# A graph-attention layer on one core: one projection stream, adjacency a tile ahead, and a last stage with its products on VectorE

**Trace summary.** How to read it: one execution, slowest core, us unless ns; L and a number is a source line. 1 busy time by engine, 2 the same in 40 slices (tenths; PEclk the granted TensorE clock), 3 DMA queues, 4 the chain that set the end, 5 groups by cost and what they waited for, 6 DMA issues and landing times.

```text
span 565.1 us, 15420 instructions
## 1 busy us (share of the span) xinstructions
PE 520.7 (92%) x6843; PEld 465.8 (82%) x6843; DVE 503.2 (89%) x773; ACT 424.6 (75%) x421; POOL 47.9 (8%) x64
## 2 busy tenths in 40 slices
PE   4998899567999999999999999999999999899992
PEld 3886787467999999999999999999999999544440
DVE  4667578999869998999999999999999879989997
ACT  1466576998969889999999999999996966132230
POOL 4000000000000000000000000000000000545543
PEclk9799999698999999999999999999999999999997
DMA  7987450102011020110201102101012030013433
GB/s 265 414 307 262 146 173 8 77 1 77 10 67 51 28 77 2 77 77 2 75 12 68 77 2 77 61 17 77 2 77 77 2 133 2 1 57 120 131 123 130
DMA packets 13619, 48.61 MB, mean 86 GB/s; under 512 B 1712, under 2 KB 2736, under 8 KB 9584
## 3 DMA queue, kind: packets, MB, share of 16 engines
q1 hardware_dynamic: 13264, 47.58, 23.3%
q10 hardware_dynamic: 288, 0.03, 0.0%
HBM read 43.29 MB, written 4.33 MB: 84 GB/s over the span
## 4 chain that ended last, share of the span: by engine, by line
PE 57%; DVE 21%; ACT 16%; issue 5%; DMA 1%; POOLq 0%; POOL 0%; SPq 0%; DVEq 0%; ACTq 0%
PE sums L353 30%; PE bank L365 15%; ACT tring L510 10%; PE sums L287 7%; DVE tring L704 3%; DVE Vp L763 2%; ACT tring L437 2%; DVE tring L690 2%; DVE Vp L771 2%; DVE adj L598 2%; DVE Vp L767 2%; ACT low L499 1%; DVE Vp L778 1%; PE sums L271 1%; PE sums L415 1%
## 5 line engine op out<-in xcount | busy, mean ns | idle before, releaser
L510 ACT ACTIVATE tring<-abc,ab 128x2048 int8<-128x2048 f32 x157 | 305.5, 2023 | 0.0
L353 PE MATMUL sums<-Vp,tring 128*128 128x132 f16 x4096 | 245.5, 223 | 12.6 <-DVE tring L704 5.4
L353 PEld LDWEIGHTS sums<-Vp,tring 128*128 128x128 fp8e4 x4096 | 240.7, 99 | 15.4 <-issue 9.5
L704 DVE TENSOR_TENSOR tring<-adj,tring 128x512 uint32<-128x512 uint32 x256 | 167.3, 687 | 9.9 <-ACT tring L510 9.5
L365 PE MATMUL bank<-Vp,adj 128*128 128x132 f16 x2048 | 127.7, 222 | 4.6 <-ACT acc L484 3.9
L365 PEld LDWEIGHTS bank<-Vp,adj 128*128 128x128 fp8e4 x2048 | 123.4, 97 | 5.5 <-issue 4.3
L690 DVE TENSOR_SCALAR tring<-abc,ab 128x2048 int8<-128x2048 f32 x99 | 126.9, 1282 | 0.0
L287 PE MATMUL sums<-Vp,abc 128*128 128x272 f32 (+2 forms) x288 | 69.7, 397 | 2.4 <-DMA Vp<-in_L_gnn_W_seq_dram 1.7
L287 PEld LDWEIGHTS sums<-Vp,abc 128*128 128x128 f32 x288 | 54.8, 204 | 12.8 <-issue 2.1
L415 PE MATMUL sums<-abc,Vp 128*128 128x512 f32 x128 | 58.5, 601 | 2.4 <-ACT Vp L542 2.4
L545 ACT ACTIVATE Vp<-Vp 128x512 f32<-128x512 f32 x16 | 10.1, 631 | 51.5 <-DVE Vp L763 51.5
(11 more groups left out here) (72 smaller groups left out, 309.3 us busy)
## 6 DMA issues: line engine op xcount, KB each, us to landing
Vp<-in_adj_dram SPq DMA_DIRECT2D x16, 1024.0 KB, 5.5
abc<-a_rows SPq DMA_DIRECT2D x15, 1024.0 KB, 4.7
abc<-in_x_dram SPq DMA_DIRECT2D x16, 256.0 KB, 6.6
Vp<-in_x_dram SPq DMA_DIRECT2D x16, 256.0 KB, 2.9
out_dram<-Vp SPq DMA_DIRECT2D x16, 256.0 KB, 2.1
Vp<-in_L_gnn_W_seq_dram SPq DMA_DIRECT2D x4, 256.0 KB, 6.7
abc<-in_L_gnn_W_out_dram SPq DMA_DIRECT2D x1, 1024.0 KB, 6.4
Vp<-in_L_gnn_b_out_dram SPq DMA_DIRECT2D x1, 256.0 KB, 6.6
```

The source lines that it names most:

```text
L353: mm = pe.matmul(bank[b][:, c * 2 * VW:(c + 1) * 2 * VW], slot(jt)[:, it * P:(it + 1) * P].bitcast(F8), Vp[:, h, jt, :, :], start=(jt == 0 ...
L510: act.activation(slot(jt), row(h), ACT.Sign, bias=ab[:, jt, H + h:H + h + 1], scale=-1.0).then_inc(u_ready, 1)
L704: dve.tensor_tensor(words, adj8[:, jt, :].bitcast(U32), words, ALU.bitwise_and).then_inc(t_ready, 1)
```

**Starting point.**

| what | value |
|---|---|
| time, median of 3 runs | 564.62 us |
| the profiled execution's own time; its span in the profile | 566.93 us; 565.1 us |
| TensorE, VectorE, ScalarE, GpSimd busy | 520.7, 503.2, 424.6, 47.9 us |
| projections, line 287, busy | 69.7 us |
| output products, line 415, busy | 58.5 us |
| Exp in the last stage, line 545, x16 | 631 ns each |
| head products on GpSimd, line 813, x16 | 1487 ns each |
| cast of an adjacency tile, line 437, x16 | 1913 ns each |

**Task.**

```python
seq = (x @ W_seq).reshape(N, H, DH)
score1 = einsum('nhd,d->hn', seq, a1); score2 = einsum('nhd,d->hn', seq, a2)
scores = leaky_relu(score1[:, :, None] + score2[:, None, :], 0.2)
scores = scores + (1.0 - adj)[None] * -65500.0
hidden = einsum('hij,jhd->ihd', softmax(scores), seq).reshape(N, 512)
out = layernorm(x + elu(hidden @ W_out + b_out))
```

**Patch.** The first projection is made in one piece, with the folded columns. a1 and a2 come as one row and are spread over the partitions by a TensorE product instead of a broadcasting load. Adjacency tile t is turned right after projection t, its cast runs one tile ahead. The scores are turned and spread in four parts among the last projections. Exponentials and scales are made for head 0 first and for the others during head 0. In the last stage the head products go from GpSimd to VectorE, the minimum of z and 0 on VectorE becomes a Relu of -z on ScalarE, followed by Exp with scale -1, and the normalised output is written one tile later than its sum instead of two.

```diff
-TURNS = ((), (), (0,), (1,), (2,), (3,), (4, 5), (6, 7)) + tuple((t,) for t in range(8, NT))
...
-ADJ_SUMS_AT = 6
+ADJ_SUMS_AT = (None, 2) + (6,) * (H - 2)
...
-        turned_a = (bank[0], bank[1], bank[2], bank[4])
+        turned_a = (bank[0], bank[0], bank[1], bank[4])
+        spread_a = (bank[2], bank[0], bank[1], bank[4])
...
+            for r, a in enumerate((a1, a2)):
+                sp.dma_start(a12_row[:, r * DH:(r + 1) * DH], a.rearrange("(o d) -> o d", o=1)).then_inc(a12_loaded, 16)
...
-            def project(t, columns=slice(0, WC)):
-
+            def project(t):
                 r = t % 2
-                if columns.start == 0:
...
+                pe.wait_ge(x_copied, t + 1)
+                if t >= 2:
+                    pe.wait_ge(seq_copied, t - 1)
                 for k in range(KT):
-                    if t == 0 and columns.start == 0:
-                        pe.wait_ge(w_loaded[k], 16)
-                    if t == 0 and columns.start > 0:
+                    if t == 0:
                         pe.wait_ge(wa_ready, 2 * k + 2)
                     for s in range(2):
-                        mm = pe.matmul(bank[2 + 2 * s + r][:, columns], xT[:, r, k * P:(k + 1) * P], Wx[:, k, s, columns],
...
+                        mm = pe.matmul(bank[2 + 2 * s + r][:, 0:WC], xT[:, r, k * P:(k + 1) * P], Wx[:, k, s, :],
+                                       start=(k == 0), stop=(k == KT - 1))
+                mm.then_inc(seq_made, 1)
...
+            pe.wait_ge(ones_set, 1)
+            pe.wait_ge(a12_loaded, 32)
+            pe.matmul(bank[5][:, 0:2 * DH], ones[0:1, :], a12_row, start=True, stop=True).then_inc(a12_spread, 1)
             turn_x(0)
-            project(0, slice(0, half))
...
+            for t in range(NT - 2):
                 turn_x(t + 1)
                 project(t)
-                for it in TURNS[t]:
-                    turn_adj(it)
+                turn_adj(t)
+            turn_x(NT - 1)
+            pe.wait_ge(x_copied, NT - 1)
+            turn_a(range(0, 4))
+            project(NT - 2)
+            turn_adj(NT - 2)
+            turn_adj(NT - 1)
+            pe.wait_ge(a_copied, 1)
+            turn_a(range(4, 8))
             pe.wait_ge(x_copied, NT)
-            pe.wait_ge(ab_copied, NT // 2)
-            turn_a(range(0, NT // 2))
+            turn_a(range(8, 12))
             project(NT - 1)
+            def spread_row0(c):
+                pe.wait_ge(a_copied, c + 1)
+                pe.matmul(spread_a[c], ones[0:1, :], aT[0:1, c * 512:(c + 1) * 512], start=True, stop=True).then_inc(row0_spread, 1)
             pe.wait_ge(seq_copied, NT - 1)
-            turn_a(range(NT // 2, NT - 1))
-            turn_adj(NT - 1)
+            spread_row0(0)
+            turn_a(range(12, 15))
             pe.wait_ge(ab_copied, NT)
-            turn_a(range(NT - 1, NT))
...
+            turn_a(range(15, NT))
+            spread_row0(1)
             pe.wait_ge(mx_ready, 1)
             pe.wait_ge(adj_ready[0], NT // 2)
             pe.transpose(bank[6][0:2 * H, 0:P], mx, idf).then_inc(mx_turned, 1)
-            spread_row0(1)
+            spread_row0(2)
             pe.wait_ge(diag_ready, 1)
             pe.matmul(bank[6][:, 0:2 * H], ones[0:2 * H, :], diag[0:2 * H, :], start=True, stop=True).then_inc(mx_spread, 1)
-            spread_row0(2)
             spread_row0(3)
...
-            act.dma_start(a12[:, 0:DH], a1.rearrange("(o d) -> o d", o=1).partition_broadcast(P)).then_inc(a12_loaded, 16)
-            act.dma_start(a12[:, DH:2 * DH], a2.rearrange("(o d) -> o d", o=1).partition_broadcast(P)).then_inc(a12_loaded, 16)
...
-            copy_x(0)
...
             def copy_a(c):
                 act.wait_ge(a_turned, c + 1)
                 act.copy(aT[:, c * 512:(c + 1) * 512], turned_a[c][0:H, :]).then_inc(a_copied, 1)
-            for c in range(4):
-                copy_a(c)
             def copy_row0(c):
                 act.wait_ge(row0_spread, c + 1)
-                act.copy(row(0)[:, c * 512:(c + 1) * 512], turned_a[c]).then_inc(row0_copied, 1)
-
+                act.copy(row(0)[:, c * 512:(c + 1) * 512], spread_a[c]).then_inc(row0_copied, 1)
+            copy_x(0)
+            cast_adj(0)
+            for t in range(NT - 1):
+                copy_x(t + 1)
+                if t == NT - 2:
+                    copy_a(0)
+                cast_adj(t + 1)
+                if t % 2 == 0 and t > 0:
+                    copy_adj(t - 1)
+            copy_a(1)
+            copy_a(2)
             copy_adj(NT - 1)
             copy_row0(0)
+            copy_a(3)
             copy_row0(1)
-            act.wait_ge(e_in, 1)
...
             copy_row0(2)
             copy_row0(3)
+            for n, heads in enumerate((slice(0, 1), slice(1, H))):
+                act.wait_ge(e_in, n + 1)
+                act.activation(E[:, :, 1, heads], E[:, :, 0, heads], ACT.Exp, scale=-SLOPE).then_inc(e_out, 1)
+                act.wait_ge(e_out, 2 * n + 1)
+                act.activation(E[:, :, 0, heads], E[:, :, 0, heads], ACT.Exp, scale=-1.0).then_inc(e_out, 1)
...
-                    act.wait_ge(zmin_ready, i)
-                    act.activation(et[:, (i - 1) % 2, :], et[:, (i - 1) % 2, :], ACT.Exp).then_inc(e_ready, 1)
+                    q = (i - 1) % 2
+                    act.wait_ge(z_ready, i)
+                    if i >= 3:
+                        act.wait_ge(elu_ready, i - 2)
+                    act.activation(et[:, q, :], zt[:, q, :], ACT.Relu, scale=-1.0).then_inc(zneg_ready, 1)
+                    act.wait_ge(zneg_ready, i)
+                    act.activation(et[:, q, :], et[:, q, :], ACT.Exp, scale=-1.0).then_inc(e_ready, 1)
...
+            dve.memset(ones, 1.0).then_inc(ones_set, 1)
+            dve.wait_ge(a12_spread, 1)
+            dve.tensor_copy(a12, bank[5][:, 0:2 * DH]).then_inc(a12_copied, 1)
+            dve.wait_ge(a12_copied, 1)
...
+            fix_adj(0)
             for t in range(NT):
-                fix_adj(t)
...
+                if t + 1 < NT:
+                    fix_adj(t + 1)
+                if t % 2 == 1:
+                    copy_adj(t - 1)
                 copy_ab(t)
...
-            dve.tensor_tensor(E[:, :, 0, :], ab[:, :, H:2 * H], Mrow, ALU.add).then_inc(e_in, 1)
+            for heads in (slice(0, 1), slice(1, H)):
+                dve.tensor_tensor(E[:, :, 0, heads], ab[:, :, H:2 * H][:, :, heads], Mrow[:, :, heads], ALU.add).then_inc(e_in, 1)
...
+            def scale_factors(n, heads):
+                dve.wait_ge(e_out, 2 * n + 2)
+                for s in range(2):
+                    dve.scalar_tensor_tensor(out=Es[:, :, s, heads], in0=E[:, :, s, heads], scalar=LO[s],
+                                             in1=vinv[:, heads].unsqueeze(1).to_broadcast([P, NT, heads.stop - heads.start]),
+                                             op0=ALU.mult, op1=ALU.mult).then_inc(e_scaled, 1)
+            scale_factors(0, slice(0, 1))
...
+                        scale_factors(1, slice(1, H))
+                        dve.wait_ge(e_scaled, 4)
+                        dve.wait_ge(scales_set, 2)
...
+            def hidden(i):
+                if i >= HID:
+                    dve.wait_ge(h_turned, i - HID + 1)
+                dve.tensor_tensor(hid[:, i % HID, :].rearrange("p (h d) -> p h d", h=H), seq[:, i, :, 0:DH],
+                                  rden[:, i, :].unsqueeze(2).to_broadcast([P, H, DH]), ALU.mult).then_inc(hid_ready, 1)
...
+                dve.wait_ge(rden_ready, 1 + part)
+                if part == 0:
+                    for i in range(ITB):
+                        hidden(i)
             dve.wait_ge(bout_loaded, 16)
-            for i in range(NT + 2):
+            for i in range(NT + 1):
                 r, q = i % 2, (i - 1) % 2
                 if i < NT:
                     dve.wait_ge(z_made, i + 1)
                     dve.tensor_tensor(zt[:, r, :], bank[r], bout, ALU.add).then_inc(z_ready, 1)
-                if 1 <= i <= NT:
-                    dve.wait_ge(e_ready, i)
+                if i >= 1:
+                    dve.wait_ge(rstd_ready, i)
                     if i >= 3:
-                        dve.wait_ge(out_ready, i - 2)
-                    dve.scalar_tensor_tensor(out=yt[:, q, :], in0=zt[:, q, :], scalar=0.0, in1=et[:, q, :],
+                        dve.wait_ge(stored[q], 16 * ((i - 1) // 2))
+                    dve.tensor_scalar(ot[:, q, :], yt[:, q, :], mv[:, q, 0:1], rstd[:, q:q + 1],
+                                      ALU.subtract, ALU.mult).then_inc(out_ready, 1)
+                if i + ITB < NT:
+                    hidden(i + ITB)
+                if i < NT:
+                    dve.wait_ge(e_ready, i + 1)
+                    dve.scalar_tensor_tensor(out=yt[:, r, :], in0=zt[:, r, :], scalar=0.0, in1=et[:, r, :],
                                              op0=ALU.max, op1=ALU.add).then_inc(elu_ready, 1)
-                if i < NT:
...
+                    dve.wait_ge(elu_ready, i + 1)
```

(86 more changed lines are left out.)

10 lines of the change are left out of this document (removed).

**Outcome.** Faster: a run takes 1.4% less time than it did.

The changed kernel took 557.09 us in the median of four runs (556.31 to 557.91), beside 564.65 us for the kernel before: a ratio of 0.986, 95% interval 0.9833 to 0.9887, so 7.6 us faster. Timed again on another chip the ratio was 0.9854 (0.9826 to 0.9881). The forecast was 2.8 us. The profiled execution took 556.78 us, its span is 554.9 us.

The account below looks back on a forecast made before the run. It took TensorE with bubbles to bound the kernel before the first head and VectorE to pace the last stage; -4 - 0.8 + 2.0 = -2.8 us gave 561.8 us, range 557.0 to 567.0.

Parts of the forecast that it names:

- the first stage: Stage before the first head, bound by TensorE with bubbles: 4 us gained, from adjacency tiles cast one tile ahead.
- the hand-over: Passage to the heads: 0.8 us gained, as one head's factors are made first and the last adjacency copy leaves the tail.
- the heads: Between first and last stage: untouched apart from where they start, so treated as shifted, with no term in the sum.
- the last stage: From VectorE's first sum to the end, 71.4 us before: 1.6 us more for periods and tail, +0.4 for head products, together +2.0.
- TensorE's idle time in the middle of the first stage: Two 10 us stretches, TensorE busy 7.86 and 8.38 us: 3.8 us idle, waiting for adjacency casts and copies, to be gained.
- the lead of one tile: First stage: casting each adjacency tile one ahead gives waits 4.56 us of slack; ScalarE (3.7) and VectorE (3.9) fit beneath.
- the third projection would end about when it did: First stage's opening: the first projection waits for the last folded column, so the third ends near 29 us as before.
- the two small loads: Opening: two small loads go ahead of the weights, making the last folded column, ready at 17.6 us, maybe 0.5 later.
- a closed loop of 4.35 us per tile: Last stage: sum, two ScalarE passes, three dependent VectorE passes and aggregate, 4.35 us per tile; old late tiles 3.53 us.

**Why the prediction had the direction right and the size wrong.**

The forecast was 2.8 us faster: 4 from the first stage, 0.8 from the hand-over to the heads (from the last projected tile's scores to the first values of head 0), nothing from the heads, less 2.0 in the last stage. Measured were 7.6 us. **The main cause of the gain is the first stage's adjacency order:** with the old order put back in the changed kernel the time rose by 9.4 us, to 566.74 us, no faster than the kernel before. The second cause is one number in head 1, the tile at which ScalarE begins to copy the adjacency sums out (ADJ_SUMS_AT, 2 instead of 6), which alone made the kernel before 5.8 us faster. The new last stage costs some of this: with the old one put back the kernel ran in 553.27 us, about 5 us faster by its ratio.

**The step of the prediction that failed is that the heads were put at nothing**, as untouched apart from where they start. From their first values to the first final sum the kernel took 386.58 us instead of 390.66, since TensorE no longer waited 3.9 us in head 1 for the copies of the adjacency sums. With that one number put back, the changed kernel took 563.01 us, 3.9 us under the kernel before by its ratio and near the forecast. That nearness is luck, for the other three terms were mis-sized too and in good part cancel: the first stage gained 8 to 10 us and not 4, the hand-over lost time instead of gaining 0.8, and the last stage with its finishing part cost 3.6 us and not 2.0.

Point by point:

- **That TensorE's idle time in the middle of the first stage would go: right, and mis-sized.** Counted were the 3.8 us idle in two stretches. From the end of the third projection to the last tile's scores the kernel before took 67.7 us (29.35 to 97.06) and the changed one 61.4 (25.41 to 86.81), 6.3 us less. TensorE's idle time fell by the 3.8 us that were counted, from 4.2 to 0.4 us; its busy time fell by 2.5 us more, from 63.5 to 61.0. Part of this is its clock: the old stretch from 50 to 60 us ran at a mean granted clock of 0.83, between TensorE's levels of 1.2 and 2.4 GHz, after 2.1 us of waiting. The idle time was taken as the whole loss; the lower clock behind it was not counted.
- **That the lead of one tile is what does it: half the truth.** The prediction had TensorE wait for casts and copies. In the kernel before it waited for VectorE's copy, 3.8 us in two waits, where two tiles turned at one projection left the bank of the next turn occupied; VectorE had begun those copies late, after waits of 2.75 and 3.51 us for the next cast. With the old turns and the lead, the waits for the copy were the same (3.9 us); with one turn per projection and no lead, TensorE waited 3.9 us for mended tiles, which come after the cast. The lead alone, or one turn per projection alone, each left the kernel about 5 us slower than both together (562.78 and 562.46 us).
- **That the third projection would end about when it did, near 29 us: wrong, a step of 3.9 us.** It ended at 25.41 us instead of 29.35. The prediction let the two small loads push the weights back by 0.5 us; in fact the two broadcasting loads had held them up, and without them the weights were first used at 4.98 us, not 7.85. With the broadcasting loads put back they were first used at 8.12 us. The old opening also ran its third projection in 6.31 us, and in a second profile 5.52, against 3.83 at full clock (granted 0.60 from 23.0 to 29.35 us); the new one shows no such stretch. But an earlier opening counts only with an order behind it that has no idle time: with the old order put back it gave nothing.
- **That the hand-over gains 0.8 us: wrong in sign.** It took 7.20 us instead of 5.96 (6.14 in a second profile of the old part), and 6.4 to 8.1 in other profiles of the changed part. The granted clock from 90 to 95 us was 0.58, and the last two products that spread head 0's row of scores over the partitions took 1.77 us on the chain, against 1.05 for the two before them. Moving head 0's two exponentials ahead of the last copy of that row gave no time (557.08 us beside 557.33). Why the hand-over became longer is not settled by a run.
- **That the heads are only shifted: wrong, 4 to 6 us missed.** With the copies starting at tile 6 of head 1, TensorE waited 3.9 us for them between 136 and 143 us; starting at tile 2, it did not wait for them at all. The prediction gave this line of the diff no cost and no reason for that. The page before hinted at it: TensorE's row reads 9 tenths in nearly all slices of the heads, but 5, 6 and 7 in the three from 99 to 141 us.
- **That the last stage becomes a closed loop of 4.35 us per tile and costs 2.0 us: right, and a little small.** The period was 4.41 us, the stage 74.3 instead of 71.4 us, and the finishing ahead of it 0.66 us longer. The old loop was no faster in most tiles: nine of its fifteen periods took 4.37 to 4.39 us, in the tiles where one of GpSimd's products held VectorE's minimum up by 0.85 us, and only the last two took 3.53. So the move off GpSimd took one loss away and the closed chain put as much back; the difference lies at the ends, with a first period of 4.33 us instead of 1.87 and the last two 4.30 instead of 3.53, against a tail 2.0 us shorter. With the loop opened and the same work on the same engines the period fell to 3.88 us and the time to 550.62 us. What the prediction did not have is that the output's wait for GpSimd's deviation (15 waits, 6.3 us in all) closes a second loop of nearly the same length.

What is not settled is how the broadcasting loads delay the weights, and how much of the time that is: the profile says 2 us, the ratios do not resolve it. The parts also do not add up to the 7.6 us: put back one by one they come to 9.4, 4.4, some 2 and -5 us, since an earlier opening is worth 0 or some 2 us by what comes behind it.

**What to carry to other kernels.**

Price every line of a diff at the stretch where it acts, also one number: over most of the heads TensorE was busy 9 tenths, but in the stretch where one constant acted it was busy 7 tenths, and there the constant removed a wait of 3.9 us. When work is moved off a busy engine, draw the new loop first: with one more ScalarE pass and its hand-overs in a closed chain the new last stage cost 3 us in the profile and 5 by the ratios, and with the consumer one turn later it ran 6.7 us faster than that. Against the old last stage (553.27 us) the opened one (550.62 us) is ahead by 1 to 3 us, which the ratios do not resolve. A stage that runs back to back in its middle turns an earlier start into time; here, one with waits on its own schedule did not.

**What the runs showed of the hardware.**

A product on GpSimd held up one operation of VectorE. Rows of the kernel before: the same minimum (line 763) while a product of GpSimd runs, and later, when none does:

```profile
509.02 1.41 POOL L813 TENSOR_TENSOR Vp<-acc,Vp 128x512 f32<-128x512 f32 x1
509.44 1.27 DVE L763 TENSOR_SCALAR Vp<-Vp 128x512 f32<-128x512 f32 x1
...
548.86 0.42 DVE L763 TENSOR_SCALAR Vp<-Vp 128x512 f32<-128x512 f32 x1
```

It took 1.27 us instead of 0.42 and ended at 510.71 us, 0.28 us behind the product's end (509.02 + 1.41). The Trainium skill, page "SBUF — State Buffer", section "SBUF: two separate sides", says that VectorE and GpSimd share one pair of ports under an exclusive lock, which some kinds of VectorE operation need, so that whichever comes second is blocked until the first has finished. This trace agrees in the main: the minimum began second and ended only behind the product, 0.85 us late; what it still took behind the product, 0.28 us, is less than its 0.42 us alone. The same 0.85 us separates the old loop's periods with a product (4.38 us) from those without (3.53 us).

TensorE's clock fell to or near the lower of its two levels, 1.2 GHz, behind waits of 1 to 3 us in all and once without any. At the hand-over of the changed kernel TensorE's weight loads had waited 0.76 and 0.41 us for small results. These are its busy times before the clock fell and in the stretch where it fell (start and end, length, busy us of PE, PEld, DVE, ACT and POOL, granted clock, DMA share, GB/s):

```profile
86.00:90.00 4.00, 4.00 (x14) 1.55 (x13) 2.69 (x11) 1.66 (x3) 0.00 (x0) 1.00 0.03 6
90.00:95.00 5.00, 2.58 (x6) 0.66 (x4) 3.18 (x12) 2.94 (x8) 0.75 (x2) 0.58 0.27 79
```

In the opening of the kernel before it fell while TensorE was busy throughout. The 32 products of this row, of 16 columns each, ran ahead of the fall and into it; below it is the stretch in which the clock fell and the one behind it:

```profile
18.20 4.11 PE L287 MATMUL sums<-Vp,abc 128*128 128x16 f32 x32
```

```profile
16.00:23.00 7.00, 7.00 (x49) 6.72 (x49) 4.30 (x14) 2.90 (x5) 0.00 (x0) 0.87 1.02 414
23.00:29.35 6.35, 6.35 (x22) 4.78 (x21) 2.93 (x9) 2.49 (x3) 0.00 (x0) 0.60 1.02 412
```

The Trainium skill, page "TensorE: Matmul & The Clock Gate", section "Part 1: The HAM clock gate", says that a gate sets the array's clock to half or full by how busy TensorE was just before. The last stage agrees in kind: eight products took 5.40 us behind two waits of 1.45 and 0.54 us, 6.71 us behind two of 0.85 and 1.74 us, and 3.60 us otherwise. In the opening the clock fell with no wait in TensorE's row. What each such fall costs at the end was not measured by itself, and whether the narrow products brought on the one in the opening was not tested.
